# Residuals of four layers summed by TensorE in PSUM, measured there by VectorE and copied out by ScalarE

**Trace summary.** One profiled execution on the slowest core, in us unless ns is written; L12 is line 12 of the kernel. 1 busy time (PEld: TensorE's weight loads), 2 busy tenths in 40 slices (PEclk: granted clock), 3 DMA queues, 4 the chain that ended last, 5 costly groups with the idle time before them and its releaser, 6 DMA issues.

```text
span 874.1 us, 15633 instructions
## 1 busy us (share of the span) xinstructions
PE 776.4 (89%) x6353; PEld 685.4 (78%) x6353; DVE 483.8 (55%) x940; ACT 354.1 (41%) x704; POOL 342.4 (39%) x300
## 2 busy tenths in 40 slices
PE   4889886977999999999998799879999999999457
PEld 3676655755889999999986477678999999998345
DVE  0264559977464233333356767366565756544875
ACT  0122238724146666655522144354444444423120
POOL 0430010997064444444213666263345543402430
PEclk9899997997979999999998859989999999999659
DMA  9500040000003362212041000011422232000000
GB/s 374 195 0 2 1 193 0 1 0 1 1 1 116 132 230 97 78 69 97 2 171 46 1 2 2 1 55 41 157 73 73 74 131 87 2 1 1 3 4 25
DMA packets 11702, 55.47 MB, mean 63 GB/s; under 512 B 2450, under 2 KB 3428, under 8 KB 7536
## 3 DMA queue, kind: packets, MB, share of 16 engines
q1 hardware_dynamic: 11632, 54.49, 17.0%
HBM read 53.90 MB, written 0.58 MB: 62 GB/s over the span
## 4 chain that ended last, share of the span: by engine, by line
PE 68%; DVE 14%; POOL 8%; ACT 4%; issue 3%; DMA 2%; SPq 1%; DVEq 0%; POOLq 0%; ACTq 0%
PE PS L453 65%; POOL bc L1046 4%; POOL bc L1045 3%; PE PS L802 1%; DMA bc<-w_tok_dram 1%; DMA ring<-ws_dram 1%; PE PS L647 1%; DVE bc L1639 1%; DVE st L1430 1%; PE PS L470 1%; DVE bc L1697 1%; DVE xn L1451 1%; DVE bc L1770 1%; POOL rstd L1000 1%; DVE h L1517 1%
## 5 line engine op out<-in xcount | busy, mean ns | idle before, releaser
L453 PE MATMUL PS<-bc_r 128*128 128x272 f32 x1568 | 308.4, 290 | 4.5 <-DVE bc_r L1509 3.0
L453 PEld LDWEIGHTS PS<-bc_r 128*128 128x128 f32 x1568 | 251.9, 189 | 5.7 <-DVE bc_r L1509 3.0
L453 PE MATMUL PS<-bc_r,ring_r 128*128 128x272 f32 x784 | 225.4, 290 | 0.0
L453 PE MATMUL PS<-bc 32*32 32x68 f32 (+12 forms) x2006 | 154.5, 324 | 45.9 <-DVE bc L1948 14.6
L453 PEld LDWEIGHTS PS<-bc 32*32 32x32 f32 (+9 forms) x2006 | 110.1, 161 | 83.4 <-issue 17.4
L453 PEld LDWEIGHTS PS<-bc_r,ring_r 128*128 128x128 f32 x784 | 148.7, 190 | 0.0
L1056 POOL TENSOR_TENSOR ring_r<-ring,bc_r 128x512 fp32r<-128x512 f32 x64 | 87.2, 1365 | 98.6 <-ACT bc_r L1271 97.6
L1090 POOL TENSOR_TENSOR ring_r<-ring,bc_r 128x768 fp32r<-128x768 f32 x44 | 83.5, 1900 | 102.6 <-ACT bc_r L1353 101.6
L1737 DVE TENSOR_TENSOR bc_r<-w_in,bc_r 128x544 fp32r<-128x544 f32 x64 | 47.3, 742 | 120.4 <-ACT bc_r L1293 120.2
L453 PE MATMUL PS<-ring_r,bc_r 128*128 128x272 f32 x512 | 100.9, 292 | 1.1 <-issue 0.6
L1000 POOL TENSOR_TENSOR rstd<-var,cst 119x3 f32<-119x3 f32 (+3 forms) x16 | 14.1, 898 | 203.8 <-DVE var L1437 176.1
(11 more groups left out here) (257 smaller groups left out, 1009.0 us busy)
## 6 DMA issues: line engine op xcount, KB each, us to landing
ring<-ws_dram SPq DMA_DIRECT2D x11, 1536.0 KB, 6.6
ring<-ws_dram SPq DMA_DIRECT2D x16, 1024.0 KB, 4.9
bc<-w_cat_dram SPq DMA_DIRECT2D x1, 3080.0 KB, 16.5
bc<-weight_row SPq DMA_DIRECT2D x8, 272.0 KB, 5.5
bc<-w_o_dram SPq DMA_DIRECT2D x2, 1024.0 KB, 14.3
ring<-w_all_dram SPq DMA_DIRECT2D x8, 256.0 KB, 5.3
bc<-patches_dram SPq DMA_DIRECT2D x1, 1632.0 KB
w_in<-w_in_dram SPq DMA_DIRECT2D x1, 1024.0 KB, 5.8
```

The lines of the kernel that those rows point to most:

```text
L453: return nc.tensor.matmul(dst, lhsT, rhs, start=start, stop=stop)
```

**Starting point.**

| | before |
|---|---|
| median time of 3 runs | 878.39 us |
| profiled execution: its time, its span | 876.2 us, 874.1 us |
| mean granted TensorE clock | 0.927 of full speed |
| TensorE matmuls busy | 776.4 us (89%) |
| VectorE busy | 483.8 us (55%) |
| ScalarE busy | 354.1 us (41%) |
| GpSimd busy | 342.4 us (39%) |
| chain that ended last: PE, DVE, POOL, ACT | 68%, 14%, 8%, 4% |

**Task.**

```python
def _layernorm(x, axis=-1, eps=1e-05):
    m = jnp.mean(x, axis=axis, keepdims=True)
    v = jnp.var(x, axis=axis, keepdims=True)
    return (x - m) / jnp.sqrt(v + eps)
...
    h = h + _L0_attn_ref(_layernorm(h, axis=-1), ...)
    h = h + _L0_ffn_ref(_layernorm(h, axis=-1), ...)    # routed attention: "f0" in the kernel
    h = h + _L1_attn_ref(_layernorm(h, axis=-1), ...)   # state-space scan: "m"
    h = h + _L1_ffn_ref(_layernorm(h, axis=-1), ...)    # experts, with biases: "f1"
    h = h + _L2_attn_ref(_layernorm(h, axis=-1), ...)
    h = h + _L2_ffn_ref(_layernorm(h, axis=-1), ...)    # gated experts: "f2"
    h = h + _L3_attn_ref(_layernorm(h, axis=-1), ...)
    h = h + _L3_ffn_ref(_layernorm(h, axis=-1), ...)
```

**Modification.** TensorE adds `h` to the sums of four layers with matmuls of the identity (`residual`), VectorE takes the statistics from PSUM (`measure`), and ScalarE copies the sums to `h` (`take_out`) once a bank's tiles are measured. In layer f0 the sums move to five banks, their waits for `sum_h` go, and the filler of 38 matmuls becomes 32. In layer m the fifth sum moves from bank 0 to bank 2. ScalarE prepares one chunk of the next weights (`high1`) ahead of the transposes of n1f and five after them, where it prepared all six ahead.

```diff
+        TAKEN = {"f0": ([5, 6, 7, 4, 3], 1, "n1"), "m": ([4, 4, 5, 5, 2], 2, "n1f"),
+                 "f1": ([0, 1, 2, 3, 4], 1, "n2"), "f2": ([0, 1, 2, 3, 4], 1, "n3")}
+
+        def sum_at(stage, i):
+            banks, share, _ = TAKEN[stage]
+            at = D * (i % share)
+            return PS[:N[i], banks[i], at:at + D]
...
+            def residual(stage, i, start=True):
+                nc.tensor.matmul(sum_at(stage, i), ident[:N[i], :N[i]], h[:N[i], i, :], start=start, stop=True,
+                                 skip_group_check=True)
...
-                keep_busy(7, 38)
+                keep_busy(7, 32)
+                for i in range(3):
+                    residual("f0", i)
...
+                residual("f0", 3)
                 pe.wait_ge(sem("f0_xp"), 4)
+                residual("f0", 4)
                 pe.wait_ge(sem("f0_GT"), 4)
                 for i in range(TILES):
-                    b = 5 + i % 3
-                    if i >= 3:
-                        pe.wait_ge(sem("sum_h"), nth_sum("f0", i - 3))
                     for gk in range(4):
-                        last = mm(PS[:N[i], b, 0:D], GT[:, gk, T0[i]:T0[i] + N[i]], xp[:, gk, :], gk == 0, gk == 3)
+                        last = nc.tensor.matmul(sum_at("f0", i), GT[:, gk, T0[i]:T0[i] + N[i]], xp[:, gk, :],
+                                                start=False, stop=True, skip_group_check=True)
...
                 def project_out(c, tiles):
                     for i in tiles:
-                        o = PS[:N[i], 4 + i // 2, D * (i % 2):D * (i % 2) + D] if i < 4 else PS[:N[i], 0, 0:D]
-                        last = nc.tensor.matmul(o, cv[:, c, T0[i]:T0[i] + N[i]], w_out[:, c, :], start=c == 0 and i % 2 == 0,
-                                                stop=c == INNER - 1, skip_group_check=True)
+                        if c == 0:
+                            residual("m", i, i % 2 == 0)
+                        last = nc.tensor.matmul(sum_at("m", i), cv[:, c, T0[i]:T0[i] + N[i]], w_out[:, c, :], start=False,
+                                                stop=True, skip_group_check=True)
...
                 for i in range(TILES):
                     if i == 4:
                         pe.wait_ge(sem("moe_ev"), 2 * stage - 1)
+                    residual(f"f{stage}", i)
                     if stage == 1:
-                        mm(PS[:N[i], i, 0:D], rwT[0:E1, T0[i]:T0[i] + N[i]], w_b2[0:E1, :])
+                        nc.tensor.matmul(sum_at("f1", i), rwT[0:E1, T0[i]:T0[i] + N[i]], w_b2[0:E1, :], start=False,
+                                         stop=True, skip_group_check=True)
...
+            def take_out(stage):
+                _, share, L = TAKEN[stage]
+                for i in range(TILES):
+                    act.wait_ge(sem("norm_bn"), nth_bn(L, min(i - i % share + share, TILES) - 1))
+                    A(h[:N[i], i, :], sum_at(stage, i), ACT.Copy).then_inc(sem("sum_h"), 1)
...
                 act.wait_ge(sem("sum_ps"), nth_sum("m", TILES - 1))
-                for q in range(PREP1):
+                take_out("m")
+                high1(0)
+                norm_T("n1f")
+                for q in range(1, PREP1):
                     high1(q)
-                norm_T("n1f")
...
-                    V.bn_stats(st[:N[i - 1], i - 1, :], src[:N[i - 1], i - 1, :]).then_inc(sem("norm_bn"), 1)
+                    V.bn_stats(st[:N[i - 1], i - 1, :], src[:N[i - 1], i - 1, :] if stage is None else sum_at(stage, i - 1))\
+                        .then_inc(sem("norm_bn"), 1)
...
+                        if stage is not None:
+                            dve.wait_ge(sem("sum_h"), nth_sum(stage, i))
                         V.tensor_scalar(to[:N[i], i, :], src[:N[i], i, :], mv[:N[i], i, 0:1], rstd[:N[i], w, i:i + 1],
                                         ALU.subtract, ALU.mult).then_inc(sem("norm_xn"), 1)
...
+            def measure(stage):
+                _, share, L = TAKEN[stage]
+                ready = lambda i: ("sum_ps", nth_sum(stage, min(i - i % share + share, TILES) - 1))
+                for i in range(1, TILES):
+                    norm_stats(L, i, h, ready(i - 1), stage)
+                norm(L, h, xn, ready(TILES - 1), stage)
...
-                add_out("m", [4, 4, 5, 5, 0], "n1f", 2)
+                measure("m")
```

More of the change, by code:

```diff
@@ L690, in back @@
                         last = nc.tensor.matmul(PS[:N[i], i, 128 * dd:128 * dd + 128], xT[:, dd, T0[i]:T0[i] + N[i]], ident,
-                                                start=stage == 2 and dd == 0, stop=True, skip_group_check=True)
+                                                start=False, stop=True, skip_group_check=True)
                     last.then_inc(sem("sum_ps"), 1)
@@ L1202, in _ @@
             if stop >= 3:
+                take_out("f0")
                 norm_T("n1")
@@ L1302, in _ @@
                 act.wait_ge(sem("ld_f1"), 96)
+                take_out("f1")
                 norm_T("n2b")
@@ L1384, in _ @@
             if stop >= 7:
+                take_out("f2")
                 norm_T("n3")
@@ L1422, in link, with norm_stats @@
                 dve.wait_ge(sem("dve_chain"), done[0])
-            def norm_stats(L, i, src, ready=None):
+            def norm_stats(L, i, src, ready=None, stage=None):
                 if 1 <= i <= TILES:
@@ L1441, in norm_stats, with norm @@
                         ins.then_inc(sem("norm_var"), 1)
-            def norm(L, src, dst, ready=None):
-                norm_stats(L, TILES, src, ready)
+            def norm(L, src, dst, ready=None, stage=None):
+                norm_stats(L, TILES, src, ready, stage)
                 norm_stats(L, TILES + 1, src)
@@ L1620, in _ @@
                         .then_inc(sem("f0_GT"), 1)
-                add_out("f0", [5 + i % 3 for i in range(TILES)], "n1")
+                measure("f0")
                 V.memset(flag[:, 0:1], 0.0).then_inc(sem("f0_done"), 1)
@@ L1751, in _ @@
                         collect(e, 1, rwb1[:, e, :], e == E1 - 1)
-                add_out("f1", list(range(TILES)), "n2")
+                measure("f1")
             if stop >= 5:
@@ L1882, in _ @@
                         collect(e, 2, rwb2[e], e == E2 - 1)
-                add_out("f2", list(range(TILES)), "n3")
+                measure("f2")
             if stop >= 7:
```

**After the run.** The edit cost 0.53% of the run time.

| | before | changed |
|---|---|---|
| median time of 7 runs | 877.6 us (872.41 to 879.81) | 881.97 us (879.26 to 884.1) |
| ratio, 95% interval | | 1.0053 (1.0027 to 1.0079) |
| profiled execution: its time, its span | 876.2 us, 874.1 us | 881.63 us, 879.5 us |
| mean granted TensorE clock | 0.927 | 0.928 |
| TensorE matmuls busy | 776.4 us | 786.4 us |

What follows compares the result with a forecast made beforehand. It took TensorE's sums, filler and transposes to bound the layer ends: 1.6 + 1.5 + 0.8 - 0.4 = 3.5 us on 878.4 gives 881.9, stated as 881 us because that median was near its runs' top; 8 in 10 between 874 and 886 us.

Steps and rivals of the forecast that it cites:

- four terms: At four layer ends: scan layer 1.6, first expert layer 1.5, second 0.8 us later, layer 0 0.4 us gained; 3.5 us more.
- What bounds the layer ends: At the layer ends, TensorE's added matmuls and filler hold back the transposes, though VectorE sheds five additions of about 0.4 us.
- The rival in the prediction: At layer ends, VectorE's chain sets the restarts: three gains of 1.6 us and the 0.4 give 873 us; no separate chance.
- ScalarE's copies behind m: At the layer ends: copies are issued while rstd is computed and should not end last; no size given.
- Layer m, forecast 1.6 us later: Scan layer's end: residuals add 2.2 us, TensorE idles only 0.61 us before the transposes, which start 1.6 us later.
- Layer f1, forecast 1.5 us: First expert layer's end: residuals add 2.2 us against 0.71 us idle time, so 1.5 us later.
- Residuals add 2.2 us: First expert layer's end: five matmuls added to TensorE, which run without a gap into the sums, cost 2.2 us.
- Layer f2, forecast 0.8 us: Second expert layer's end: after gaps, with 0.19 us idle before the transposes, 0.8 us later.
- the gaps swallow part of the 2.2 us: Second expert layer: gaps of 0.93 and some 0.3 us around the first sums absorb part of the residuals' 2.2 us.
- Layer 0, forecast 0.4 us gained: Layer 0's end, no filler behind its sums: three residuals replace filler, one addition comes off the end, 0.4 us gained.
- The clock as a rival: TensorE's granted clock: one more 21.9 us slice at 6 tenths, not 9, gives 889 us; slower by over 1%: 8%.

**Why the prediction was right, and where its terms were not.**

The time lies in the range (881.97 us for 881 forecast) and the direction was right. Of the four terms that made the sum, layer f1's was less than half of what the traces show, layer m's stood at m's end but was given back behind it, layer f2's came to nearly nothing, and layer 0's gain was about twice as large.

The main cause of the measured loss is the end of layer f1. There TensorE got five residual matmuls between five bias matmuls, all ahead of the sums, the filler and the transposes. With that layer's end alone put back as it was, the kernel took 876.7 us, 0.9982 of the kernel before (0.9956 to 1.0008), where the changed kernel has 1.0053 (1.0027 to 1.0079). In the traces that end grew by 3.4 us at equal clock.

- **What bounds the layer ends.** The prediction said that TensorE's own order (sums, filler, transposes) and not VectorE's chain sets when the next layer starts, so that TensorE's added work is lost time and VectorE's saving is not won. That held. VectorE reached the first normalised row behind m 3.0 us after its first statistics instead of 4.5 us, and yet the transposes came later. With 8 filler matmuls for 14 they started 0.7, 1.0 and 1.2 us earlier behind m, f1 and f2. The rival in the prediction, that VectorE's chain sets the restarts and the time falls to 873 us, is refuted by this. ScalarE's copies behind m were over 0.3 us before they were needed, as forecast.
- **Layer m, forecast 1.6 us later.** Its end grew by 1.4 us (15.3 to 16.7 us), so the term was right where it was read. What failed is that it was counted as a loss of time. From m's first output projection to f1's first bias matmul the kernel before needs 221.4 to 222.2 us, and three traces with m's new end and the full filler 221.0 to 221.1 us. With the ends of m and f1 put back it is 220.9 us. What goes with it is the clock. In the kernel before an idle gap of 0.6 us stood between filler and transposes, and the router's matmuls behind ran at 1.2 GHz; in the changed kernel the gap is gone, they ran at 2.4 GHz, and the half clock behind m came later and lasted 6.8 us instead of 10.2 us. With a filler of 8 matmuls for 14, gap, 10.2 us and slow router were back, and the stretch took 223.7 us. That the gap brings the half clock is still not shown: the kernel with m and f1 put back has the gap and 6.8 us. The prediction had weighed the clock only as a risk of more loss.
- **Layer f1, forecast 1.5 us.** This is the term that was mis-sized. "Residuals add 2.2 us" was priced at the 0.445 us that a matmul takes in layer m. Taking turns with bias matmuls of 8 rows, both kinds took 0.62 us, and the ten took 6.0 us where the five had taken 2.3 us: 3.7 us added. The trace of the kernel before had the price: a matmul of 34 or of 8 rows between matmuls of 128 rows takes 0.61 to 0.62 us there (16.79 to 17.40 us, and 859.82 to 860.44 us). At equal clock the layer's end grew from 9.7 to 13.1 us, by 3.4 us. With the residuals in one group and the bias matmuls in another the ten took 4.9 us. The half clock during f1's sums, which cost 1.6 us in the trace of the changed kernel, does not need the change: one of three traces of the kernel before shows it too, and so does the one trace with f1's end alone put back. It stands in all three traces with f1's new end and in two of the five with the old one (three of the kernel before, two of variants that put it back), too few to say whether the change makes it more frequent. Over this stretch and the next together, up to the first rstd of layer f2's norm, in which half clock here is made up for by full clock there, the changed kernel took 122.6 us and the five traces with the old end 118.0 to 121.5 us, 119.5 us in the mean, which is 3.1 us less.
- **Layer f2, forecast 0.8 us.** The step "the gaps swallow part of the 2.2 us" was too cautious: they swallowed nearly all. The five residuals took 2.33 us while VectorE gathered the last expert, the sums ended 0.4 us later, and the transposes came 0.1 us later.
- **Layer 0, forecast 0.4 us gained.** The right sign, too small: 15.6 to 15.7 us against 16.4 to 16.6 us in traces with little or no half clock, 0.7 to 1.0 us gained. Two of its five residuals do not replace filler, and the prediction put them at nothing: the sums began 2.9 us after f0's output matmuls where it had been 2.4 us. From there to the transposes it took 10.1 us instead of 11.4 us. With statistics straight from the banks GpSimd had the first rstd at 116.68 us, ahead of the last sum; before, it followed VectorE's last addition. Timeline of the changed kernel, where L600 makes the sums:

```profile
116.68 0.85 POOL L1019 TENSOR_TENSOR rstd<-var,cst 119x3 f32<-119x3 f32 x1 [54.27 <-DVE var L1469]
117.62 0.43 DVE L1461 BATCH_NORM_STATS2 st<-PS 68x6 f32<-68x256 f32 x1 [1.01 <-PE PS L600]
```

- **The clock as a rival.** The prediction's way to 889 us was one more slice of 21.9 us at 6 tenths. It did not come: the mean granted clock was 0.928, and 0.927 before. Work at 6 tenths in place of 9 takes half as long again and not, as it said, a third longer; the 7 us behind the 889 still follow, since a slice at 6 tenths does a third less.

Put together from the traces, f0 -0.8, m with what follows up to f1 -0.5, f1 +3.1 to +3.4 and f2 +0.1 make 1.9 to 2.2 us. The measured 4.7 us has an interval of 2.4 to 6.9 us, so the traces explain a little less than its lower end. The rest, some 2.5 us, was not found in any changed stretch. In the profiled pair 3.8 of the 5.4 us between the spans lie ahead of layer 0's output matmuls, where no changed instruction held anything up, and two more traces of the kernel before, unchanged, show 2.8 and 3.1 us of that. The unchanged stretches differ by as much between traces of one kernel, and whether the change shifts them on average stays open. That the forecast came within 1 us is therefore partly luck, a matter of errors that cancelled.

**What to carry to other kernels.**

Before work is moved from one engine to another, ask which engine's own order of instructions ends the stretch, and whether filler sized for the old wait stands between the new work and the next stage. Price an added matmul between those that will be its neighbours, not from another layer, and keep matmuls of few weight rows together. Look for that price in the trace at hand: it may stand there already, in another layer. And where a difference of some us is read from one pair of traces, take a second trace of the same kernel first: here some 3 of 5.4 us were there between two traces of one kernel.

**What the runs showed of the hardware.**

Matmuls with 119 rows of weights and with 8 rows, in turns, took 0.62 us each (256 columns, float32), against 0.44 to 0.48 us for either kind in a group; the weight load stood idle 0.34 us at each change. One of 34 rows between matmuls of 128 rows took 0.61 us, with the same idle time on both sides. With 8 columns, changes between 128 rows and 1 row showed no such idle time, and neither did 119 against 128 rows with 256 columns.

A gap of 0.45 to 0.61 us between filler and transposes went with 3.8 to 7.2 us at half clock up to the first expert matmul, and no gap with 1.0 to 2.4 us; 1.4 us more of matmuls at that layer's end cost no time that the traces show.

The clock fell to 0.50 for some 3.4 us at f1's end in five of eight traces, with TensorE's matmuls back to back, whether or not the residuals were there; in three, two of them of the kernel before, it did not.
